# Turning the keys in the setup: transposes grouped by kind and all 128 wide, and two jobs of ScalarE moved

**Profiler page.** How to read it: one execution, slowest core, us unless ns; L and a number is a source line. 1 busy time by engine, 2 the same in 40 slices (tenths; PEclk the granted TensorE clock), 3 DMA queues, 4 the chain that set the end, 5 groups by cost and what they waited for, 6 DMA issues and landing times.

```text
span 1484.0 us, 47486 instructions
## 1 busy us (share of the span) xinstructions
PE 1391.6 (94%) x15788; PEld 872.6 (59%) x15788; DVE 938.6 (63%) x2672; ACT 1015.4 (68%) x1814; POOL 763.2 (51%) x708
## 2 busy tenths in 40 slices
PE   6898999999999999777999899999999999879998
PEld 6643666666666667445333366666666666755554
DVE  6457655555555555878888765555555555675565
ACT  2466888888888885364566788888888888631111
POOL 6033666666666674000888366666666667620000
PEclk7799999999999999889999899999999999979999
DMA  9020000000000004100000100000000000300000
GB/s 295 1 86 1 2 0 0 0 0 0 0 0 0 0 1 148 52 1 29 1 1 0 60 2 0 0 0 0 0 0 0 0 0 1 127 1 1 0 15 15
DMA packets 5887, 31.19 MB, mean 21 GB/s; under 512 B 841, under 2 KB 2889, under 8 KB 3529
## 3 DMA queue, kind: packets, MB, share of 16 engines
q1 hardware_dynamic: 5828, 30.35, 5.8%
HBM read 29.30 MB, written 1.05 MB: 20 GB/s over the span
## 4 chain that ended last, share of the span: by engine, by line
POOL 38%; PE 25%; issue 23%; DVE 9%; ACT 2%; POOLq 1%; DMA 1%; SPq 0%; DVEq 0%; ACTq 0%
POOL r_w L415 37%; PE psum L819 2%; PE psum L1085 2%; PE psum L820 2%; PE psum L821 2%; PE psum L1086 2%; PE psum L1087 2%; PE psum L1118 1%; PE psum L860 1%; POOLq L414 1%; DMA r_w<-in_kcos 1%; PE psum L1121 1%; PE psum L1120 1%; PE psum L1025 1%; DVE pr L1195 1%
## 5 line engine op out<-in xcount | busy, mean ns | idle before, releaser
L415 POOL TENSOR_TENSOR r_w<-pr 128x512 bf16<-128x512 f32 x512 | 536.6, 1049 | 307.0 <-ACT pr L568 290.3
L568 ACT ACTIVATE pr<-psum 128x512 f32<-128x512 f32 x768 | 458.3, 597 | 94.8 <-PE psum L921 57.1
L942 PE MATMUL psum<-v,r_w 128*128 (+2 forms) x3328 | 379.7, 192 | 0.0
L938 PE MATMUL psum<-v,pr 128*128 (+1 forms) x3072 | 354.7, 193 | 3.5 <-DVE r_ctx L1244 1.7
L940 PE MATMUL psum<-v,pr 128*128 (+1 forms) x3072 | 350.4, 193 | 0.0
L938 PEld LDWEIGHTS psum<-v,pr 128*128 128x128 bf16 x3072 | 288.4, 97 | 95.0 <-issue 20.9
L940 PEld LDWEIGHTS psum<-v,pr 128*128 128x128 bf16 x3072 | 283.9, 97 | 76.1
L920 PE MATMUL psum<-r_q,k 128*128 (+2 forms) x832 | 316.7, 381 | 3.6 <-issue 1.0
L921 PE MATMUL psum<-r_q,k 65*128 (+2 forms) x832 | 318.2, 382 | 0.0
L942 PEld LDWEIGHTS psum<-v,r_w 128*128 128x128 bf16 (+1 forms) x3328 | 307.0, 98 | 0.0
L1213 DVE CUSTOM_DVE_ANT_0 r_w<-psum,r_w 128x401 bf16<-128x401 f32 x512 | 294.3, 578 | 0.4 <-issue 0.3
(11 more groups left out here) (262 smaller groups left out, 2284.8 us busy)
## 6 DMA issues: line engine op xcount, KB each, us to landing
r_q<-in_wq SPq DMA_DIRECT2D x2, 2048.0 KB, 21.9
r_q<-in_kcq SPq DMA_DIRECT2D x2, 1536.0 KB, 20.8
r_w<-in_ff SPq DMA_DIRECT2D x3, 1024.0 KB, 8.2
r_q<-in_down SPq DMA_DIRECT2D x2, 1088.0 KB, 11.6
r_w<-in_gate SPq DMA_DIRECT2D x2, 1056.0 KB, 6.4
r_q<-in_up SPq DMA_DIRECT2D x2, 1056.0 KB, 6.3
r_ctx<-in_wo SPq DMA_DIRECT2D x1, 2048.0 KB, 31.9
r_q<-in_wo SPq DMA_DIRECT2D x1, 2048.0 KB, 12.5
```

What stands on the lines that cost most here:

```text
L415: nc.gpsimd.tensor_tensor(exp_low[0:rows, slot, :], exp_f[slot][0:rows], exp_high[slot][0:rows], ALU.subtract).then_inc(low_pool[l], 1)
L568: nc.scalar.activation(exp_f[SLOT_OF[t]][0:ROWS[t]], psum[0:ROWS[t], BANK_OF[t], :], ACT.Exp).then_inc(exp_done[l], 1)
L938: pe.matmul(psum[:, 4, at:at + V1], high, vt[:, 0:V1], start=t == 0 and j == 0, stop=False, skip_group_check=True)
L942: last = pe.matmul(psum[:, 4, at:at + V1], low, vt[:, 0:V1], start=False, stop=t == LT - 1, skip_group_check=True)
```

**Timings so far.**

- median of 3 runs: 1483.44 us (1476.0 to 1492.54)
- the profiled execution: time, span: 1485.92 us, 1484.0 us
- TensorE busy (share of the span): 1391.6 us (94%)
- ScalarE, VectorE, GpSimd busy: 1015.4, 938.6, 763.2 us
- mean granted TensorE clock over the span: 0.958
- first transpose of a key tile starts: 39.01 us
- last transpose of a key tile starts: 77.16 us
- first matmul of the queries starts: 78.06 us

**Computes.**

```python
kv_rope = kv_c * cos + rotate_half(kv_c) * sin          # (4, 1601, 64), used as keys and as values
q_big  = einsum('bshk,hkq->bshq', q_hk, w_kc_q)
q_r    = einsum('bshq,hqr->bhsr', q_big, W_qr)
k_r    = einsum('bld,hdr->bhlr', kv_rope, W_kr)
attn   = softmax(einsum('bhsr,bhlr->bhsl', q_r, k_r), axis=-1)
ctx_c  = einsum('bhsl,bld->bhsd', attn, kv_rope)
...
x = x + L0_xattn(layernorm(x), ctx); x = x + L0_ffn(layernorm(x))
x = x + L1_xattn(layernorm(x), ctx); x = x + L1_ffn(layernorm(x))
```

**Patch.** Four things, all in the setup. TensorE transposes first all high tiles of a group and then all low ones; a low transpose takes 128 columns of `v` (62 high columns, the two of ones and the 64 low ones) in place of the 64 low ones alone, so that the low part comes out on partitions 64 to 127, from which VectorE copies it to rows 0 to 63 of `k2`. The rounding of the rotated context into `v` goes from VectorE to ScalarE, ahead of its two copies to `kd_high`. VectorE subtracts the low part of a batch after the addition of the next batch. ScalarE copies the two groups B out of PSUM after the second batch, where it did so after the fourth.

```diff
--- before.py
+++ after.py
@@ -224,7 +224,7 @@
             sem(n) for n in ("d_ff0", "d_rot", "d_gate", "d_up", "d_down", "d_route", "d_out"))
         const_set = sem("const_set")
         rope_sin, rope_cos, c_rot, kd_ready = sem("rope_sin"), sem("rope_cos"), sem("c_rot"), sem("kd_ready")
-        v_ready, k_turned, k_high, k_low = sem("v_ready"), sem("k_turned"), sem("k_high"), sem("k_low")
+        v_high, v_ready, k_turned, k_high, k_low = (sem(n) for n in ("v_high", "v_ready", "k_turned", "k_high", "k_low"))
         x_high, x_low = sem("x_high"), both("x_low")
         ln_var = [sem(f"ln_var{n}") for n in range(4)]
         ln_std = [sem(f"ln_std{n}") for n in range(4)]
@@ -626,11 +626,13 @@
             for b in range(BATCH):
 
                 act.wait_ge(c_rot, b + 1)
+                nc.scalar.activation(v[:, b * LT:b * LT + LT, 0:D], crot[b], ACT.Copy).then_inc(v_high, 1)
                 for a in range(2):
                     last = nc.scalar.activation(kd_high[:, b * LT:b * LT + LT, a, :], crot[b], ACT.Copy)
                 last.then_inc(kd_ready, 1)
-            for n in range(4, 6):
-                prep_group(0, n)
+                if b == 1:
+                    for n in range(4, 6):
+                        prep_group(0, n)
             for n, (b, tiles) in enumerate(KV_GROUPS):
                 act.wait_ge(k_turned, n + 1)
                 lo, cols = b * LK + tiles[0] * P, sum(ROWS[t] for t in tiles)
@@ -795,6 +797,7 @@
 
             def turn_keys():
 
+                pe.wait_ge(const_set, 4)
                 for n, (b, tiles) in enumerate(KV_GROUPS):
                     pe.wait_ge(kd_ready, b + 1)
                     pe.wait_ge(v_ready, b + 1)
@@ -806,7 +809,10 @@
                         at, rows = (t - tiles[0]) * P, ROWS[t]
                         pe.transpose(high[:, at:at + rows], kd_high[0:rows, b * LT + t, :, :].rearrange("p a d -> p (a d)"),
                                      identb[0:rows, 0:rows])
-                        last = pe.transpose(low[0:D, at:at + rows], v[0:rows, b * LT + t, VLO:VW],
+                    for t in tiles:
+
+                        at, rows = (t - tiles[0]) * P, ROWS[t]
+                        last = pe.transpose(low[:, at:at + rows], v[0:rows, b * LT + t, VW - P:VW],
                                             identb[0:rows, 0:rows])
                     last.then_inc(k_turned, 1)
                     if 6 + n < len(PREP[0]):
@@ -1326,15 +1332,18 @@
                     dve.wait_ge(rope_sin, 3 + b)
                     last = nc.vector.tensor_tensor(craw[:, b, :, :], craw[:, b, :, :], kcos, ALU.mult)
                 done(last)
+                def value_low(b):
+                    tiles = slice(b * LT, b * LT + LT)
+                    dve.wait_ge(v_high, b + 1)
+                    nc.vector.tensor_tensor(v[:, tiles, VLO:VW], crot[b], v[:, tiles, 0:D], ALU.subtract).then_inc(v_ready, 1)
+
                 for b in range(BATCH):
                     if b >= 2:
                         dve.wait_ge(rope_cos, b - 1)
                     nc.vector.tensor_tensor(crot[b], craw[:, b], crot[b], ALU.add).then_inc(c_rot, 1)
-                    dve.wait_ge(c_rot, b + 1)
-
-                    tiles = slice(b * LT, b * LT + LT)
-                    done(nc.vector.tensor_copy(v[:, tiles, 0:D], crot[b]))
-                    nc.vector.tensor_tensor(v[:, tiles, VLO:VW], crot[b], v[:, tiles, 0:D], ALU.subtract).then_inc(v_ready, 1)
+                    if b:
+                        value_low(b - 1)
+                value_low(BATCH - 1)
 
             def prep_low_part(l, n):
                 g = PREP[l][n][1]
@@ -1364,7 +1373,7 @@
                     dve.wait_ge(k_turned, n + 1)
                     lo, cols = b * LK + tiles[0] * P, sum(ROWS[t] for t in tiles)
                     nc.vector.tensor_copy(k2[0:D, lo:lo + cols],
-                                          bank(6 + n % 2).bitcast(BF16)[0:D, 0:cols]).then_inc(k_low, 1)
+                                          bank(6 + n % 2).bitcast(BF16)[D:P, 0:cols]).then_inc(k_low, 1)
                     if 6 + n < N_FROM:
                         prep_low_part(0, 6 + n)
 
```

**After the run.** Change in run time: -1.4%.

| | before | after |
|---|---|---|
| median | 1485.39 us (6 runs, 1476.0 to 1492.54) | 1462.91 us (6 runs, 1460.78 to 1467.28) |
| ratio | | 0.9858, 95% interval 0.9823 to 0.9892 |
| the profiled execution: time, span | 1485.92 us, 1484.0 us | 1460.78 us, 1458.8 us |
| TensorE's granted clock rises to 2.4 GHz while the keys are turned | 56.5 us | 41.8 us |
| first transpose of a key | 39.01 us | 38.59 us |

The change makes the kernel 22.5 us faster. Of the 25.1 us between the two spans, 16.2 us are gained before the queries begin, 3.1 us between there and the first exponential (60.2 us before, 57.1 us after), and 5.8 us behind it, where the change does not act.

The account below looks back on a forecast made before the run. The queries begin only when every key group is turned and copied, so setup savings reach the end. TensorE's idle time (4.2 us) plus transposes (7.5 us) gave 11.7 us: 1483.4 - 11.7 = 1471.7 us, predicted 1472 us, range 1463 to 1481 us.

Parts of the forecast that it names:

- the sum of 11.7 us: Setup before the queries: 4.2 us from TensorE's idle time plus 7.5 us from the transposes, taken off 1483.4 us.
- The spacing of the transposes: Key transposes on TensorE: one width throughout starts one every 0.055 us, against 0.165 us when 128*128 and 128*64 weights alternate.
- The discount on it: Last four key groups: no product beside them, ScalarE's 0.60 us copy per group takes over; 7.5 us counted of 11.4 us.
- The idle stretch: TensorE idle 4.72 us after the first key group, awaiting ScalarE's copies of two small products; copying earlier gains 4.2 us.
- The wait for ScalarE's first key copy at the third group: ScalarE's batches end at about 44.9 us, its first key copy comes as late as before (45.44 us); TensorE meets it there.
- The clock was taken as fixed until about 55 us: TensorE at 1.2 GHz until then; an earlier rise gives 2 us more, thinner work holding it low 3 us less.
- The way to a slower time: Key transposes stay apart by weight loads and waits, clock at 1.2 GHz throughout: about 1485 us; no separate chance given.
- the transposes' term: 104 key transposes in the setup, each 0.11 us sooner, make 11.4 us, of which 7.5 us was counted.

**Why the prediction fell short.**

The prediction was 1472 us, with a range of 1463 to 1481 us and a chance of only 0.25 for faster by over 1%. The kernel took 1462.91 us, 1.42% less than before and just under the range. The direction and both mechanisms (transposes that start more closely, an idle stretch of TensorE that closes) were right; the sum of 11.7 us was about half of the 22.5 us, because one term was counted too small and one was missing.

The main cause of the gain is the width of the transposes. Before, a 128-wide and a 64-wide one took turns, and every change of width held TensorE up by about 0.11 us: one started every 0.165 us. All 128 wide, one starts every 0.056 us at 2.4 GHz. With the new transposes alone (grouped by kind and 128 wide, nothing else changed) the kernel took 1469.44 us, ratio 0.9869 (0.9797 to 0.9941). That it is the width, not the order, is shown by two kernels that differ from the changed one: with wide transposes in turn, the spacing was 0.056 us and the time 1466.29 us; with narrow low ones grouped, so with two changes of width per group in place of eight, the four narrow ones were as close as wide ones and the time was 1467.08 us. Each of the two keeps nearly all of the gain.

Step by step:

- **The spacing of the transposes was right.** It was taken from four equal transposes elsewhere in the kernel, at 0.055 us; 0.056 us was measured. The Trainium skill, "TensorE: Matmul & The Clock Gate", section "Wait — 56ns, not 53.3ns?", gives 106.7 ns from start to start for 128 moving columns at 1.2 GHz and 55.6 ns at 2.4 GHz. The traces agree: 0.107 us (39.36 to 39.47 us in the kernel with wide transposes in turn) and 0.056 us.
- **The discount on it was the step that failed first.** Of 104 times 0.11 us = 11.4 us only 7.5 us were counted, because ScalarE's key copy of 0.60 us should take over in the last four groups. These have 26 transposes, so even if none of theirs had come through, that would have taken off 2.9 us and not 3.9 us. With the new transposes alone the stretch from the first products behind the idle stretch to the queries fell from 32.37 us to 21.32 us, by 11.0 us; the first 8 transposes lie ahead of it and gain nothing. By marks on the timelines: 3.5 us until the fourth group of products (9.74 us to 6.26 us, 18 transposes; there the clock is in it too, as the third group of products took 1.11 us in place of 2.08 us and the fourth 1.14 us in place of 1.67 us), 4.2 us from there to the first of the later products, those of 64 columns (10.91 us to 6.72 us, 34 transposes, 0.12 us each), 1.3 us to the last of these (5.59 us to 4.32 us, 18 transposes), and 2.1 us through the last four groups to the queries (6.13 us to 4.02 us, 26 transposes). At 0.109 us each the last two stretches should have given 2.0 us and 2.8 us; so the copies and other waits took 0.7 us in the last four groups and 0.7 us ahead of them.
- **The idle stretch was sized about right.** 4.2 us was counted. With ScalarE's copies of the products B moved ahead and nothing else, the queries came 4.5 us sooner after the first transpose; added to the new transposes, 5.0 us with the rounding left on VectorE and 3.4 us in the whole change. The wait for ScalarE's first key copy at the third group, which the prediction saw coming, is there in the whole change (1.62 us) and not in the other, where the first transpose came 2.2 us later. That copy came at 44.04 us, not as late as before (45.44 us).
- **The clock was taken as fixed until about 55 us (the granted clock rose at 56.5 us), with 2 us to win or 3 us to lose, and that was too little.** The clock reached 2.4 GHz at 41.8 us. In the kernel with the new transposes alone, where it rose at 51.5 us, that is worth about 1.5 us in the two groups of products. And it no longer fell where the queries begin: before, their first matmuls started every 0.43 us until 83.7 us, after it every 0.215 us. That is 2.8 us of the 3.1 us by which the stretch from the queries' start to the first exponential is shorter (57.1 us for 60.2 us). This term was not in the sum at all. It comes with the transposes: both kernels that alternate widths have the slow start (60.2 and 60.4 us to the first exponential), the five that do not have none (57.1 to 58.6 us).
- **The rounding by ScalarE was counted as no gain, rightly.** With both other parts and the rounding left on VectorE the kernel took 1463.26 us, ratio 0.9838 (0.9762 to 0.9915), and the queries began 17.8 us after ScalarE's first key copy, as in the whole change.
- **The way to a slower time did not come about.** It held that the transposes would stay apart and the clock low for the whole stretch. Even at 1.2 GHz they started every 0.107 us, and the clock rose sooner, not later.

The parts add up: 15.8 us less from the first transpose to the queries and 3.1 us less behind it are 18.9 us of the 22.5 us between the medians. The rest, 3.6 us, is within what executions differ by behind the setup: from the first exponential to the end it was 1345.7 us before and 1339.9 us after, but also 1345.6 us with wide transposes in turn and 1339.6 us with ScalarE's early copies alone, and the runs of before spread over 16.5 us. So of the 10.8 us by which the sum fell short, 3.5 us are the transposes' term (11.0 us for 7.5 us), 3.1 us the missing term behind the start of the queries, 3.6 us this rest, which is luck and no part of the mechanism, and 0.6 us what is left.

**What to carry to other kernels.**

Keep the stationary operands of neighbouring small matmuls or transposes at one width, even if half of the columns are thrown away; where two widths are needed, put all of one kind first, then all of the other. Read the spacing from start to start, not the duration of one: at 2.4 GHz all of these transposes last 0.22 to 0.24 us in the profile, whether one starts every 0.165 us or every 0.056 us. And when a change makes a run of small matmuls shorter, look at the clock in the stretch behind it too: here that was a term of its own.

**What the hardware showed that was not expected.**

- **A change of width costs 0.09 to 0.11 us** at 2.4 GHz, in either direction: 128 to 64 columns and 64 to 128. At 1.2 GHz it was about 0.13 us: a pair of alternating transposes started every 0.46 us (at 41.53, 41.99 and 42.46 us in the kernel with ScalarE's early copies alone), so one every 0.23 us, equal ones every 0.107 us. The Trainium skill, on the same page, section "Weight-path perf modes — Fast Weight Load (FWL) and DoubleRow", has a faster weight load come on by itself only when the number of weights is 128 and their type is not float32, which would put the two kinds of transposes on either side of it. The loads themselves differ little in the trace, 95 to 96 ns against 106 ns, and the step from 128-wide bfloat16 transposes to the 128-wide float32 products was not longer than between equal transposes (0.23 us from four transposes to the products); that a change of mode is the cause is not shown. A rival is as open: before, a product of 64 columns starts at 66.34 us, 0.01 us after a transpose of 64 columns at 66.33 us, which no two of the 128-wide transposes do (0.055 us at the least). So narrow ones can run side by side, and the price may be that of going from one matmul over all columns to two beside each other and back. No run separates the two.
- **Unbroken work did not raise the clock.** With ScalarE's early copies alone TensorE was busy without a gap from the products before the keys to 54 us, and stayed at 1.2 GHz; before, it also stayed there for the 10.8 us after the idle stretch. In both the clock rose during the fourth group of products, which follows the third with only two transposes of 65 positions between them. Without the alternation of widths it rose sooner: 3.2 us after the first transpose of a key in the whole change, 3.9 us with both parts and the rounding left on VectorE, 5.7 us with wide transposes in turn, 6.2 us with narrow ones grouped, and 5.1 us after the idle stretch with the transposes alone. That more closely spaced transposes raise the clock sooner fits all seven traces, but each is one execution, and so does that less of the time goes to transposes and more to products: the closer spacing changes both at once, and no run parts them.
- **The clock fell while widely spaced transposes ran alone.** Before, the last four key groups stood alone, 4.2 us of transposes 0.165 us apart. The granted clock fell at 77.0 us, ahead of the wait of 0.64 us, so the wait did not cause it, and the queries ran at 1.2 GHz for their first 5.6 us. With ScalarE's early copies alone it fell in the same place, at 74.7 us. With the whole change the last groups took 2.1 us, with waits of 0.34 and 0.90 us, and the clock did not fall. Whether the spacing counts or how long nothing but transposes ran, the runs do not tell.
